# Column parts of the first amplitude map, cut padding pixels and a later 5x5 convolution in a deformable frequency block

## The diff under test

The squares of pair 0 are made by VectorE while the transform's parts come out, and its amplitude map, its offset convolution (the map's transposes "z", then "conv", then "point") and the fields of its first scene go part by part over columns. The transform of pair 1 is spread between these parts. The six pieces of the phase map, and the four last ("point") pieces of that offset convolution, go from the prologue into the list of woven work. In the units the taps are reordered, and the pixels that fall on the padding of the outer convolution are left out of products, weighting, sum and fold; the clamps and weights on ScalarE keep their size. The 5x5 convolutions become jobs of their own: pair 0's stands behind the last unit, ahead of the mixing products of pair 1, and pair 1's at the very end. For that its input gets a place of its own in memory, which the fields give up.

```diff
+TAP_ORDER = (0, 1, 3, 4, 6, 7, 2, 5, 8)
...
+OFF_ORDER = [("z", 0), ("z", 1), ("z", 2), ("z", 3), ("conv", 0), ("z", 4), ("z", 5), ("conv", 1), ("z", 6), ("z", 7),
+             ("conv", 2), ("conv", 3), ("point", 0), ("point", 1), ("point", 2), ("point", 3)]
+AMP_CUTS = (0, 9, 17, 25, KW)
...
-STEPS = {"l0": 1, "load": 1, "fft": 12, "off": 16, "amp": 11, "pha": 19, "scene": 10, "pre": 12, "back": 58}
+STEPS = {"l0": 1, "load": 1, "fft": 12, "off": 16, "amp": 11, "pha": 19, "scene": 10, "pre": 12, "back": 52, "five": 1}
...
-    for job in side:
-        out += [("piece", job)] * (STEPS[job[0]] - opened.get(job, 0)) + [("end", job)]
+    for job in dict.fromkeys(side):
+        for step in range(opened.get(job, 0), STEPS[job[0]]):
+            if job == ("back", 1) and step == BACK_FIRST:
+                out.append(("job", ("five", 0)))
+            out.append(("piece", job))
+        out.append(("end", job))
+    out.append(("job", ("five", 1)))
     return out
-PROLOGUE = [(("l0",), 1), (("load", 0), 1), (("fft", 0), 12), (("load", 1), 1), (("amp", 0), 11), (("fft", 1), 12),
-            (("pha", 0), 6), (("off", 0, 0), 12), (("scene", 0, 0, 0), 5), (("off", 0, 0), 4)]
-WOVEN = [("scene", 0, 0, 0), ("scene", 0, 0, 1), ("pha", 0), ("off", 0, 1), ("scene", 0, 1, 0), ("scene", 0, 1, 1), ("amp", 1),
+AMP0, FFT1, OFF00, SCENE0 = ("amp", 0), ("fft", 1), ("off", 0, 0), ("scene", 0, 0, 0)
+PROLOGUE = [(("l0",), 1), (("load", 0), 1), (("load", 1), 1), (("fft", 0), 12),
+            (AMP0, 1), (FFT1, 1), (AMP0, 2), (FFT1, 4), (OFF00, 2), (AMP0, 2), (FFT1, 2), (OFF00, 3), (AMP0, 2),
+            (FFT1, 1), (AMP0, 2), (SCENE0, 1), (OFF00, 2), (FFT1, 1), (OFF00, 1), (SCENE0, 2), (OFF00, 2), (FFT1, 1),
+            (OFF00, 1), (SCENE0, 1), (FFT1, 1), (SCENE0, 1), (FFT1, 1), (OFF00, 1), (AMP0, 2)]
+WOVEN = [("scene", 0, 0, 0), ("off", 0, 0), ("scene", 0, 0, 1), ("pha", 0), ("off", 0, 1), ("scene", 0, 1, 0), ("scene", 0, 1, 1), ("amp", 1),
...
+def live(s, t):
+
+    i, n = UNITS[s]
+    _, w0, w1 = BATCHES[i]
+    a3, b3 = divmod(TAP_ORDER[n], 3)
+    part = t[:, (H if w0 == 0 and b3 == 2 else 0):(w1 - w0) * H]
+    return part.rearrange("p (w h) -> p w h", h=H)[:, :, 1:] if a3 == 2 else part
...
+        fields = sb("fields", [128, 2 * ROW + PB * IPX + 6 * NMAX])
+        polar = fields[0:PH, 0:2 * ROW]
+        place_a = fields[:, 2 * ROW:2 * ROW + PB * IPX]
...
-        k_z = u[:, 0:PB * 60 * WROW].rearrange("p (b h w) -> p b h w", b=PB, h=60)
+        k_z = [t[:, 0:PB * 60 * WROW].rearrange("p (b h w) -> p b h w", b=PB, h=60) for t in (fields, u)]
...
-                nc.gpsimd.tensor_tensor(sums[:, s // QUAD % 2, s % QUAD, 0:size],
-                                        weight_y[:, s // 2 % 2, 0, s % 2, 0:size],
-                                        weight_y[:, s // 2 % 2, 1, s % 2, 0:size], ALU.add).then_inc(summed, 1)
+                nc.gpsimd.tensor_tensor(live(s, sums[:, s // QUAD % 2, s % QUAD, :]),
+                                        live(s, weight_y[:, s // 2 % 2, 0, s % 2, :]),
+                                        live(s, weight_y[:, s // 2 % 2, 1, s % 2, :]), ALU.add).then_inc(summed, 1)
...
+                elif name == "five":
...
+                    if th == 0:
+                        sp.wait_ge(out_stored, 16 * 2 * CFILLS)
+                        load_residual(1)
...
+                    for what, i in OFF_ORDER:
+                        if what == "z":
+                            pe.wait_ge(map_ready[br], th * AMPS + i // 2 + 1 if br == 0 else th + 1)
...
-                    nc.tensor.matmul(bank[:, 0:size], tab[:, scene, 0, j * 128:(j + 1) * 128],
-                                     clamp_x[:, s // 2 % 2, 0, s % 2, 0:size], start=True, stop=False)
+                    nc.tensor.matmul(live(s, bank), tab[:, scene, 0, j * 128:(j + 1) * 128],
+                                     live(s, clamp_x[:, s // 2 % 2, 0, s % 2, :]), start=True, stop=False)
                     pe.wait_ge(clamp_b_ready, s // 2 + 1)
-                    nc.tensor.matmul(bank[:, 0:size], tab[:, scene, 1, j * 128:(j + 1) * 128],
-                                     clamp_x[:, s // 2 % 2, 1, s % 2, 0:size], start=False, stop=True)\
+                    nc.tensor.matmul(live(s, bank), tab[:, scene, 1, j * 128:(j + 1) * 128],
+                                     live(s, clamp_x[:, s // 2 % 2, 1, s % 2, :]), start=False, stop=True)\
...
+                    act.wait_ge(ss_ready, th + 1)
+                    for p in range(AMPS):
+                        part = slice(AMP_CUTS[p] * C, AMP_CUTS[p + 1] * C)
+                        nc.scalar.activation(s_rt[:, part], s_ss[:, part], ACT.Sqrt).then_inc(root_ready, 1)
...
+            def squares(i):
+
+                re, im, ss, rt = (t.rearrange("p (k c) -> p k c", k=KW)[:, :, i * 8:(i + 1) * 8]
+                                  for t in (s_re[0], s_im[0], s_ss, s_rt))
+                v.tensor_tensor(ss, re, re, ALU.mult)
+                link(v.tensor_tensor(rt, im, im, ALU.mult))
+                return v.tensor_tensor(ss, ss, rt, ALU.add)
...
+                    for i in range(4):
+                        n = fill()
+                        if th == 0:
+                            evacuated(dve, n)
+                            ins = squares(i)
+                            if i == 3:
+                                ins.then_inc(ss_ready, 1)
+                        yield
...
+                    for p in range(AMPS):
+                        part = slice(AMP_CUTS[p] * C, AMP_CUTS[p + 1] * C)
+                        tm, rt, ss = s_tm[:, part], s_rt[:, part], s_ss[:, part]
+                        dve.wait_ge(root_ready, th * AMPS + p + 1)
+                        link(v.tensor_scalar(tm, rt, 1e-18, None, ALU.max))
+                        link(v.reciprocal(tm, tm))
+                        yield
+                        link(v.scalar_tensor_tensor(tm, ss, 0.5, tm, ALU.mult, ALU.mult))
+                        v.scalar_tensor_tensor(s_map[th][0][:, (2 + AMP_CUTS[p]) * C:(2 + AMP_CUTS[p + 1]) * C], rt, 0.5,
+                                               tm, ALU.mult, ALU.add).then_inc(map_ready[0], 1)
...
+                            dve.wait_ge(place_ready, (th * NB + br) * OFILLS + part + 1)
...
-                    rows = weight_y[:, s // 2 % 2, j, s % 2, 0:size]
-                    v.scalar_tensor_tensor(rows, rows, 1.0, bank[:, 0:size], ALU.min, ALU.mult)\
+                    rows = live(s, weight_y[:, s // 2 % 2, j, s % 2, :])
+                    v.scalar_tensor_tensor(rows, rows, 1.0, live(s, bank), ALU.min, ALU.mult)\
```

More of the change, by code:

```diff
@@ L104, in fills @@
         return RFILLS
+    if name == "five":
+        return CFILLS
     if name == "back":
-        return CFILLS if step == BACK_FIRST + NG + 16 else int(BACK_FIRST <= step < BACK_FIRST + NG + 16)
+        return int(BACK_FIRST <= step)
     if name == "scene":
@@ L123, in steps_in_order @@
     units = 0
-    side = list(WOVEN)
+    side = [job for job in WOVEN for _ in range(STEPS[job[0]] - opened.get(job, 0))]
     def ready(job):
@@ L143, in piece @@
             opened[job] = 0
+        side.pop(0)
         out.append(("piece", job))
@@ L267, in build @@
         gn_rows = sb("gn_rows", [128, 2 * C])
[L270 to L273, removed]
+        fields = sb("fields", [128, 2 * ROW + PB * IPX + 6 * NMAX])
+        polar = fields[0:PH, 0:2 * ROW]
+        place_a = fields[:, 2 * ROW:2 * ROW + PB * IPX]
+        rest = fields[:, 2 * ROW + PB * IPX:]
+        flags_s = rest[:, 0:2 * NMAX].bitcast(BF16).rearrange("p (m f n) -> p m f n", m=2, f=2)
+        mirror = rest[:, 2 * NMAX:4 * NMAX].rearrange("p (m n) -> p m n", m=2)
+        rows_s = rest[:, 4 * NMAX:].rearrange("p (m n) -> p m n", m=2)
         spread = sb("spread", [128, LOADED, 2, 2 * NMAX])
-        polar = sb("polar", [PH, 2 * ROW])
         tab = sb("tab", [128, len(SCENES), 2, NC])
@@ L540, in load_sampled, with load_residual @@
                     sp.dma_start(dst[b * H:(b + 1) * H, :], samp_d[th, br, b]).then_inc(done, 16)
+            def load_residual(th):
+                sp.wait_ge(x1_out, 16)
+                for hh in range(2):
+                    sp.dma_start(k_x[hh * PB * C:(hh + 1) * PB * C], halves(x1_d, th)[:, :, hh]).then_inc(x1_in, 16)
             def stage(name, th=0, br=0, b=0):
@@ L603, in stage @@
                         sp.wait_ge(tab_ready, 2 * len(SCENES))
+                        load_residual(0)
                     else:
-                        sp.wait_ge(out_stored, 16 * 2 * CFILLS)
+                        sp.wait_ge(mix_ready, TRIG_PARTS)
                     rows = slice(th * PH, (th + 1) * PH)
-                    sp.wait_ge(x1_out, 16)
-                    for hh in range(2):
-                        sp.dma_start(k_x[hh * PB * C:(hh + 1) * PB * C], halves(x1_d, th)[:, :, hh]).then_inc(x1_in, 16)
                     sp.dma_start(k_am[:, 0:ROW], point_d[0, rows, :]).then_inc(parts_in[th], 16)
@@ L745, in stage @@
```

(124 more changed lines are left out.)

107 lines of the change are left out of this document (28 added, 79 removed).

## The computation

```python
x = x + _L0_conv_ref(_gn(x), ...)                       # (32, 32, 56, 56)
xf = rfft2(_gn(x)); amp, pha = abs(xf), angle(xf)       # 56 x 29
def deform_conv(x, wp, bp, wc):
    offset = conv2d(x, wp, 1) + bp
    p = p0 + p_n + offset                               # 9 taps for each pixel, bilinear
    xo = g_lt*gather(lt) + g_rb*gather(rb) + g_lb*gather(lb) + g_rt*gather(rt)
    xo = xo.reshape(b, c, h, w, KS, KS).transpose(0, 1, 2, 4, 3, 5).reshape(b, c, h*KS, w*KS)
    return conv2d(xo, wc, 1, stride=KS)                 # pad 1: some taps of row 0 and column 0 fall on padding
amp3, amp1 = deform_conv(amp, ...), conv2d(amp, w1_a, 0)
pha3, pha1 = deform_conv(pha, ...), conv2d(pha, w1_p, 0)
out_c = amp1*cos(pha3) + amp3*cos(pha1) + 1j*(amp3*sin(pha1) + amp1*sin(pha3)) + small
x = x + conv2d(abs(irfft2(out_c)), w0, 2) + b0          # w0 is 5x5
```

## The kernel as it stood

| | before |
|---|---|
| time, median of 2 runs | 1281.45 us (1279.22 to 1283.67) |
| the profiled execution's own time | 1280.72 us |
| its span on the slowest core | 1278.9 us |
| spans of the eight cores | 1264.7 to 1278.9 us |
| TensorE (PE) busy | 1170.7 us, 92% |
| VectorE (DVE) busy | 851.9 us, 67% |
| ScalarE (ACT) busy | 733.1 us, 57% |
| GpSimd (POOL) busy | 356.3 us, 28% |

### Its profile

The page is one execution under the profiler, slowest core; times in us unless marked ns, Lnnn a source line. Parts: engine busy times, 40 slices in busy tenths (PEclk is TensorE's granted clock), DMA queues, the critical chain, the costliest instruction groups (busy, mean ns, idle before and its releaser), DMA issues.

```text
span 1278.9 us, 16211 instructions; the slowest of 8 cores (1264.7 to 1278.9 us)
## 1 busy us (share of the span) xinstructions
PE 1170.7 (92%) x5110; PEld 629.8 (49%) x5110; DVE 851.9 (67%) x1388; ACT 733.1 (57%) x1012; POOL 356.3 (28%) x303
## 2 busy tenths in 40 slices
PE   3684889999999999889999999999999998999957
PEld 2561345544445545444555444555565554555444
DVE  6463588646889736878963788888846556766543
ACT  2362546666557667555776655767557545666422
POOL 1000224322223422225432222343322223333300
PEclk9796889999999999989999999999999999999969
DMA  5402735433345424444542445764444357655101
GB/s 126 133 1 51 178 107 136 132 89 116 105 132 148 125 81 121 119 130 115 144 124 68 136 117 133 201 156 133 120 111 108 102 113 180 148 131 133 44 15 27
DMA packets 71260, 146.87 MB, mean 115 GB/s; under 512 B 17492, under 2 KB 36200, under 8 KB 71048
## 3 DMA queue, kind: packets, MB, share of 16 engines
q1 hardware_dynamic: 71176, 145.83, 43.6%
HBM read 129.70 MB, written 16.09 MB: 114 GB/s over the span
## 4 chain that ended last, share of the span: by engine, by line
PE 78%; DVE 9%; DMA 4%; ACT 3%; issue 3%; SPq 2%; DVEq 0%; POOL 0%; POOLq 0%; ACTq 0%
PE ring L915 28%; PE ring L918 26%; PE ps_acc L887 4%; PE ring L753 4%; PE ring L789 2%; PE ring L871 2%; DMA u<-samp_d 2%; PE ring L899 2%; DVE early L1512 2%; DMA spread<-rows_d 1%; DVE place_a L1283 1%; PE ring L821 1%; PE ring L692 1%; PE ring L725 1%; PE ring L834 1%
## 5 line engine op out<-in xcount | busy, mean ns | idle before, releaser
L510 POOL TENSOR_TENSOR early<-early 128x392 f32<-128x392 f32 (+1 forms) x288 | 351.0, 1219 | 856.1 <-DVE early L1512 838.7
L915 PE MATMUL ring<-early,tab 128*128 128x392 f32 (+1 forms) x1152 | 511.7, 526 | 14.8 <-DVE early L1498 14.8
L918 PE MATMUL ring<-early,tab 128*128 128x392 f32 (+1 forms) x1152 | 496.2, 513 | 0.0
L1512 DVE SCALAR_TENSOR_TENSOR early<-early,ring 128x392 f32<-128x392 f32 (+1 forms) x576 | 320.2, 573 | 248.5 <-PE ring L918 233.3
L918 PEld LDWEIGHTS ring<-early,tab 128*128 128x128 f32 x1152 | 223.4, 194 | 179.9 <-issue 62.2
L915 PEld LDWEIGHTS ring<-early,tab 128*128 128x128 f32 x1152 | 209.6, 194 | 191.8 <-issue 108.1
L1147 ACT ACTIVATE early<-spread,y_bias 128x784 f32<-128x784 f32 (+1 forms) x288 | 264.7, 968 | 23.3 <-POOL early L510 17.9
L1139 ACT ACTIVATE early<-spread,y_bias 128x784 f32<-128x784 f32 (+1 forms) x144 | 140.5, 976 | 112.6 <-PE ring L918 78.1
L1140 ACT ACTIVATE early<-early,ones 128x784 f32<-128x784 f32 (+1 forms) x144 | 140.8, 978 | 4.7
L1498 DVE TENSOR_SCALAR early<-early 128x784 f32<-128x784 f32 (+1 forms) x144 | 139.3, 968 | 5.0
L1496 DVE TENSOR_SCALAR early<-spread,y_bias 128x784 f32<-128x784 f32 (+1 forms) x144 | 98.4, 683 | 22.7 <-DMA spread<-rows_d 17.8
(11 more groups left out here) (160 smaller groups left out, 771.6 us busy)
## 6 DMA issues: line engine op xcount, KB each, us to landing
spread<-rows_d SPq DMA_DIRECT2D x192, 392.0 KB, 4.5
spread<-rows_d SPq DMA_DIRECT2D x64, 448.0 KB, 5.3
spread<-rows_d SPq DMA_DIRECT2D x48, 196.0 KB, 4.6
rows_d<-rows_s SPq DMA_DIRECT2D x96, 55.1 KB
spread<-rows_d SPq DMA_DIRECT2D x16, 224.0 KB, 3.8
rows_d<-rows_s SPq DMA_DIRECT2D x32, 63.0 KB
point_d<-u SPq DMA_DIRECT2D x4, 406.0 KB, 4.2
u<-point_d SPq DMA_DIRECT2D x4, 406.0 KB
```

What stands on the lines that cost most here:

```text
L510: nc.gpsimd.tensor_tensor(sums[:, s // QUAD % 2, s % QUAD, 0:size], weight_y[:, s // 2 % 2, 0, s % 2, 0:size], weight_y[:, s // 2 % 2, 1, ...
L915: nc.tensor.matmul(bank[:, 0:size], tab[:, scene, 0, j * 128:(j + 1) * 128], clamp_x[:, s // 2 % 2, 0, s % 2, 0:size], start=True, stop=False)
L918: nc.tensor.matmul(bank[:, 0:size], tab[:, scene, 1, j * 128:(j + 1) * 128], clamp_x[:, s // 2 % 2, 1, s % 2, 0:size], start=False, stop=T ...
L1512: v.scalar_tensor_tensor(rows, rows, 1.0, bank[:, 0:size], ALU.min, ALU.mult)\
```

## On the chip

New time over old: 0.9546, so faster.

The changed kernel takes 1223.7 us (median of 9 runs) where the kernel before takes 1283.6 us (8 runs, the two known ones among them). The ratio is 0.9546, with an interval of 0.9531 to 0.9561: faster by 4.5%, about 58 to 60 us. Times here are medians of all runs, while each ratio is taken against runs of the kernel before on the same chip and leaves out the executions in which one die ran slow at a lower clock. In the profiled execution the eight cores have spans of 1212.5 to 1222.2 us.

A forecast was written before the change was run, and what follows sets the result against it. TensorE was taken to set the pace from the first units to the last, waiting before and behind them. The sum 1281.5 - 20 - 14 - 18 + 4 was given as about 1230 us, range 1212 to 1254.

The forecast's parts named there:

- The padding pixels: In the units, leaving out padding pixels cuts 1.74% of about 784 us of products: about 14 us.
- The 5x5 convolution: Pair 0's convolution leaves the units, about 18 us, and fills TensorE's 14.6 us wait behind the last unit.
- the overhang at the end: Behind the last unit, the moved convolution outlasts TensorE's wait by 3 to 4 us, entered as +4.
- The start: Before the units, rows ready near 90 us, loads beside remaining prologue, stream starting near 112 instead of 135; 20 us off.
- The named way to the other side: Interleaved prologue stalls, VectorE's pieces give back 14 us, only the convolution's 14 remain: 1267 us; within 2%, chance 0.08.

## Afterwards

### Why the prediction was right, and where a step of it was not

Forecast were 1230 us, with a range of 1212 to 1254, as a sum of three savings of TensorE's time: 20 us at the start, 14 us between the units, and a 5x5 convolution moved out of the units into a wait at the end for a net 14 us. The terms as written, 1281.5 - 20 - 14 - 18 + 4, give 1233.5 us; the forecast rounded that to 1230. The measured time is 1223.7 us after 1283.6 us. The main cause is shown: TensorE, which paces the kernel, does less or waits less in these three places. With all three undone together, and the rest of the change left in, the kernel took 1278.3 us, so they carry 54.6 of the 59.9 us. By the medians of the cores the stretch ahead of the first unit gave 25.7 us where the forecast had 20, the units gave 31.2 us where it had 32, and the end grew by 1.3 us where it had 4. So the start is the term that was mis-sized most.

**The padding pixels: right.** Forecast were 1.74% of 784 us of products, 14 us. With all columns computed again the kernel took 1237.4 us, 13.7 us more. The cut leaves runs of 55 pixels out of 56, and a pair of products of 385 such columns takes 0.64 us against 0.66 us for 392 unbroken ones, so time went with columns. The forecast saw no long waits of TensorE there. There are ten, of up to 4.0 us and 20.0 us in all, for VectorE's work on the fields of the next scenes (24.3 us before the change); they stayed and did not touch this saving.
By the Trainium skill's page "Advanced Engine Details and Errata", section "PSUM Cachelines", "Any non-contiguous AP significantly slows down matmuls" (an AP is the access pattern of an operand); taken at its word, that rule would have the cut cost time. With runs of 55 the measurement shows no such cost, and it decides.

**The 5x5 convolution: right in kind, the end mis-sized.** The forecast took 18 us out of the units and gave 4 back at the end. With the convolution among the units again the kernel took 1244.5 us, 20.8 us more, whether it stood ahead of the loads of the next pair or behind them. Ahead of them it lengthened the units by 23.6 us, and behind them by 20.2 us. The term that was mis-sized is the overhang at the end: the end grew by 1.3 us, not by 3 to 4. The convolution itself overhangs as forecast, with 19.1 us in the place of a wait of 14.6 us on the slowest cores. But the forecast left the block behind the wait as it was, and that block got faster, since TensorE no longer came to it from a wait: the mixing products took 9.05 us before and 6.24 us after (7.90 to 9.20 us on the eight cores before). With the convolution among the units, and so the wait back in its place, they took 8.91 us again. The stretches show the faster block, before first, then after (stretch, length, busy us of PE, PEld, DVE, ACT and POOL, granted PEclk as a share of full speed, DMA share, GB/s):

```profile
1211.00:1230.70 19.70, 2.50 (x18) 1.03 (x16) 8.46 (x27) 5.21 (x16) 1.01 (x1) 0.62 0.08 24
1230.70:1246.50 15.80, 15.11 (x65) 13.42 (x65) 5.61 (x19) 4.36 (x8) 0.00 (x0) 0.82 0.00 1
```

```profile
1156.60:1175.70 19.10, 19.10 (x321) 8.36 (x321) 11.11 (x36) 4.64 (x14) 0.00 (x0) 0.93 0.10 26
1175.70:1188.60 12.90, 12.32 (x68) 11.29 (x64) 4.54 (x13) 4.34 (x8) 0.00 (x0) 1.00 0.42 100
```

Before, TensorE is busy for 2.5 of 19.7 us, the granted clock (1.00 is the level of 2.4 GHz, 0.50 that of 1.2 GHz) falls to 0.62 in this stretch, and it is 0.82 in the one behind; after, TensorE is busy throughout and the products behind run at 1.00.
The Trainium skill's page "TensorE: Matmul & The Clock Gate", section "HAM oscillation — how this bites in real kernels", has the same picture: a wait drops the engine to the lower of its two levels, and the next block starts cold. These rows agree, with 0.82 against 1.00. On the slowest core some of the gain was lost further on: the first products of the last convolution took 7.15 us instead of 6.05 us, in a stretch at a granted clock of 0.63. Why they did is open, as it is why the convolution lengthens the units by 2 us more than its 18 us of work, even without a long wait for a clamp behind it.

**The start: right in kind, too small.** The forecast was that the first batch's rows are ready near 90 us, after a quarter of the offset products, that the two loads of spread rows then run beside the rest of the prologue, and that the units begin near 112 us; it took 20 us off. The first load was issued at 91.2 us on the slowest core, where before it was issued at 117.7 (the forecast's 118.3 us is the start of its transfer), no load is left in the chain of waits, and the first weighting went from 135.8 to 110.1 us, so the term was 25.7 us. Three parts of it can be told apart by first weightings (medians of the cores).

The order of the pieces is worth 13 us. With the same pieces in whole blocks, the second pair's transform ahead of the offset products, the first load was issued at 106.8 us instead of 91.9, the loads stood in the chain for 6.9 and 8.6 us, and the first weighting came at 123.3 us (1240.2 us in all). Hiding the loads alone does not bring this gain. With the transform as a block behind the first fields the loads are off the chain, and yet the first weighting came at 127.4 us and the kernel took 1245.7 us: the rows were late, with the first load at 103.5 us, and the transform itself stood in the chain for 14 us. TensorE had nothing to do while it waited for the parts of the amplitude map (7.0 us in two waits on the slowest core), and the first fields stood behind all the offset products. Of the three orders only the fine one fills that wait and has the rows early, so that the loads run beside work that is left.

Another 7 us come from the phase and point pieces that left the prologue (130.3 us with them in it, 123.3 without); the forecast named these pieces only as work that returns to the units. The last 5.5 us (135.8 against 130.3) are there with all three savings undone. The first offset product then begins 5.5 us earlier than in the kernel before; 3.7 us of that lie behind the transform, where the first offset products no longer wait for all transposes, and 1.8 us come from an earlier end of the transform, whose cause no run separates.

The named way to the other side, a prologue that stalls engine after engine, did not come about: between 60 and 97.9 us TensorE is busy for 35.9 of 37.9 us.

### What to carry to other kernels

Work that is moved into a wait of the pacing engine pays nearly in full, and the block behind the wait gains too if the engine comes to it without a pause; look for what follows the gap, not only at what fits in it. Hiding one latency with a whole block can open another gap where that block stood: list every wait of the stage and cut the filler so that each gets its share. Before a side job is put into a paced stream, look at what stands next to it in the queues' order, since a load that waits for its results can hold the stream up.

### What the runs showed of the hardware that was not expected

Matmuls over runs of 55 fp32 columns with a gap of one cost no more per column than unbroken ones: a pair of them takes 0.64 us with 385 columns and 0.66 us with 392. The cores of one execution differ by 6% behind the last unit of the changed kernel, 66.2 to 70.4 us for the same instructions, and by 0.5% between the units, 1037.2 to 1042.7 us; behind the last unit the granted clock is 1.00 on the core with 66.2 us and 0.92 on the slowest core, which has 70.1 us. And with the 5x5 convolution put among the units, one wait of TensorE of 3.5 us in a busy stream was followed by a granted clock of 0.59 in the stretch of 8 us in which it ended.
